# Two loads of the second slice moved to ScalarE's DMA queue, the third slice's loads held behind a wait

## The diff under test

ScalarE waits for `shifted_set` (GpSimd's identity) behind its preload of the activation table, and then issues the load of W's second slice and of part 0 of M2's second slice on its own queue, ahead of its casts. SyncE issues the first slices as before, then part 1 of M2's second slice, waits for the second half of W's first slice to land, and goes on with the third and fourth slices, x and the rest in the old order.

```diff
@@ SyncE @@
             for h, (a, b) in enumerate(W_HALF):
                 sp.dma_start(W_sb[:, 0, a:b], W_rows[0, :, a:b]).then_inc(ld_w_half[h], 16)
             load_m2_part(0, 1)
-            for q in range(1, Q):
+            load_m2_part(1, 1)
+
+            sp.wait_ge(ld_w_half[1], 16)
+            for q in range(2, Q):
                 sp.dma_start(W_sb[:, q, :], W_rows[q]).then_inc(ld_w[q - 1], 16)
                 for i in range(2):
                     load_m2_part(q, i)
@@ ScalarE @@
             def copy(dst, src):
 
                 return nc.scalar.copy(dst, src)
+
+            act.wait_ge(shifted_set, 1)
+            act.dma_start(W_sb[:, 1, :], W_rows[1]).then_inc(ld_w[0], 16)
+            a, b = PART[0]
+            act.dma_start(M2T_sb[:, 1, a:b], M2T_rows[1, :, a:b]).then_inc(ld_m2[1][0], 16)
 
             for q in range(Q):
                 for i, (a, b) in enumerate(PART):
```

## The program it belongs to

```python
def cond(x, language_ids, W, Wr, A, B):
    base = einsum('btd,od->bto', x, W)
    logits = einsum('btd,ed->bte', x, Wr) + LANG_BIAS * one_hot(language_ids)
    gates = softmax over the top 2 of logits, zero elsewhere
    h = einsum('btd,erd->bter', x, A)
    return base + 2.0 * einsum('bter,bte,eor->bto', h, gates, B)

def ffn(x, W_base, b_base, W_gate, W_thr, b_thr, A, B):
    base = einsum('bsd,od->bso', x, W_base) + b_base
    gate = softmax(x @ W_gate.T); thr = sigmoid(x @ W_thr.T + b_thr) / 8
    weights = relu(gate - thr), divided by its sum
    h = einsum('nd,erd->ner', x, A)
    return base + 2.0 * einsum('ner,ne,eor->no', h, weights, B)

out = x + ffn(cond(x, itok, W, Wr, A, B), W_base, b_base, W_gate, W_thr, b_thr, A2, B2)
```

## Where the time went without the edit

| | |
|---|---|
| time, median of 3 | 74.52 us (74.11 to 74.58) |
| the profiled execution's own time | 74.3 us |
| its span | 72.5 us |
| TensorE matmul busy | 69.1 us, 95% of the span |
| TensorE weight load busy | 62.5 us, 86% |
| VectorE busy | 44.8 us, 62% |
| ScalarE busy | 33.6 us, 46% |
| granted TensorE clock | 1.00 |
| read from HBM, written | 5.55 MB, 2.10 MB |

### Its profile

One profiled execution on the slowest core, in us unless ns is written; L12 is line 12 of the kernel. 1 busy time (PEld: TensorE's weight loads), 2 busy tenths in 40 slices (PEclk: granted clock), 3 DMA queues, 4 the chain that ended last, 5 costly groups with the idle time before them and its releaser, 6 DMA issues.

```text
span 72.5 us, 1211 instructions
## 1 busy us (share of the span) xinstructions
PE 69.1 (95%) x412; PEld 62.5 (86%) x412; DVE 44.8 (62%) x126; ACT 33.6 (46%) x89; POOL 10.6 (15%) x27
## 2 busy tenths in 40 slices
PE   5999999999999999999999999999999999999950
PEld 5589999999999999999868888888888888998840
DVE  2175998097910998894088995897793256303560
ACT  5322452668747610728991089649918950000000
POOL 2200000000399200006000060033008000000000
PEclk9999999999999999999999999999999999999999
DMA  0798999999500000000000000000000022720374
GB/s 3 230 294 236 359 338 368 381 350 312 193 6 0 0 0 0 0 14 0 0 5 0 0 0 0 0 0 0 0 0 0 9 111 92 270 106 0 146 270 163
DMA packets 6533, 7.71 MB, mean 106 GB/s; under 512 B 768, under 2 KB 4864, under 8 KB 6528
## 3 DMA queue, kind: packets, MB, share of 16 engines
q1 hardware_dynamic: 6528, 7.65, 31.8%
HBM read 5.55 MB, written 2.10 MB: 105 GB/s over the span
## 4 chain that ended last, share of the span: by engine, by line
PE 95%; DVE 1%; issue 0%
PE bank L392 67%; PE bank L407 21%; PE bank L495 3%; PE bank L414 2%; PE bank L402 2%; DVE xT_sb L758 1%
## 5 line engine op out<-in xcount | busy, mean ns | idle before, releaser
L392 PE MATMUL bank<-F_hi,xT_hi 128*128 128x274 f32 (+2 forms) x68 | 22.6, 332 | 0.0
L392 PE MATMUL bank<-F_lo,xT_hi 128*128 128x274 f32 (+2 forms) x68 | 22.4, 330 | 0.0
L392 PE MATMUL bank<-F_hi,xT_lo 128*128 128x274 f32 (+2 forms) x68 | 22.4, 329 | 0.0
L392 PEld LDWEIGHTS bank<-F_hi,xT_lo 128*128 128x128 f32 x68 | 12.8, 188 | 1.1
L392 PEld LDWEIGHTS bank<-F_hi,xT_hi 128*128 128x128 f32 x68 | 12.8, 188 | 1.0
L392 PEld LDWEIGHTS bank<-F_lo,xT_hi 128*128 128x128 f32 x68 | 12.8, 188 | 1.0
L732 DVE TENSOR_TENSOR xT_sb<-bank,b_sb 128x512 f32<-128x512 f32 x7 | 4.7, 689 | 8.0 <-PE bank L392 8.0
L407 PE MATMUL bank<-M2T_hi,W_lo 128*128 128x240 f32 (+1 forms) x32 | 9.3, 317 | 0.0
L288 ACT COPY hgT<-W_sb 32x128 f32<-32x128 f32 x24 | 7.1, 297 | 4.5 <-DVE W_sb L671 4.0
L288 ACT COPY M2T_sb<-W_sb 32x128 f32<-32x128 f32 x24 | 7.1, 297 | 3.8 <-DVE W_sb L671 3.2
L407 PE MATMUL bank<-M2T_lo,W_hi 128*128 128x240 f32 (+1 forms) x32 | 8.8, 320 | 0.0
(11 more groups left out here) (89 smaller groups left out, 93.4 us busy)
## 6 DMA issues: line engine op xcount, KB each, us to landing
xT_sb<-in_xT_dram SPq DMA_DIRECT2D x4, 512.0 KB, 7.8
out_dram<-xT_sb SPq DMA_DIRECT2D x7, 256.0 KB, 2.0
M2T_sb<-in_M2T_dram SPq DMA_DIRECT2D x4, 205.0 KB, 4.3
W_sb<-in_W_dram SPq DMA_DIRECT2D x3, 256.0 KB, 4.4
M2T_sb<-in_M2T_dram SPq DMA_DIRECT2D x4, 120.0 KB, 4.0
M1T_sb<-in_M1T_dram SPq DMA_DIRECT2D x1, 272.0 KB, 6.5
W_sb<-in_W_dram SPq DMA_DIRECT2D x2, 128.0 KB, 2.3
B_sb<-in_B_dram SPq DMA_DIRECT2D x1, 256.0 KB, 8.8
```

The costliest lines, as they stand in the source:

```text
L392: mm = nc.tensor.matmul(dst, lhsT, rhs, start=first and n == 0, stop=last and n == len(terms) - 1)
```

## Forecast, written ahead of the run

The prediction took TensorE to bound the kernel where the change acts, the first 8 us. Only 0.3 us of idle TensorE from shared DMA engines counted: 74.52 + 0.3 = 74.8 us, range 74.3 to 75.5.

## Timing with the edit

Run time went up by 0.98%.

The changed kernel took 75.28 us (median of 10 runs, 74.83 to 77.73), the kernel before 74.50 us (10 runs beside them, 74.10 to 74.85). The ratio is 1.0098, interval 1.0069 to 1.0126: slower by 0.7 to 1.3%, about 0.8 us. Runs over 1.5% above the fastest of the same kernel, here that of 77.73 us, are counted as slow and left out of every ratio. The profiled execution took 75.44 us with a span of 73.7 us, against 74.3 and 72.5.

A forecast was written before the change was run, and what follows sets the result against it.

The forecast's parts named there:

- An earlier second slice gains nothing, as it had 1.2 us of slack.: W's second slice: landed at 6.48, cast done at 6.91, first needed at 8.11, so an earlier landing gains nothing.
- ScalarE's issues hide: ScalarE's two issues, 0.43 us each, end about 2.9 against its first cast at 2.86: at most 0.1 us, hidden.
- issuing from two queues at once was the way to a much slower kernel: Issues hold each other up: first-slice casts start 0.5 to 0.7 us late, first matmul slips, about 75.6 us; no separate chance.
- SyncE's third slice goes out 0.2 us later through its wait, and that is hidden.: Third and fourth slices, issued some 0.2 us later, are hidden by TensorE's pace of 3.6 us for each slice.
- The new sharing makes the 205 KB late, and TensorE waits.: M2's first slice, wide part: half rate adds 0.7 us, landing near 5.45, cast done about 6.0, TensorE idle 0.3 us.
- Nothing later takes the loss back.: After the wide part of M2's first slice, the estimated 0.3 us of idle TensorE stays in the total.
- within 1%: Whole kernel: time within 1% of the kernel before, chance 0.70; slower by over 1% had 0.24, faster 0.06.

## Looking back

### Why the small loss was predicted in kind and its size was wrong

**The main cause.** The change made the kernel 0.8 us slower (74.50 to 75.28 us, ratio 1.0098, 1.0069 to 1.0126), because ScalarE's queue put 376 KB of the second slice, which TensorE first used at 8.11 us before the change, into the DMA engines beside the 205 KB of M2's first slice, the "wide part", which it used at 5.87. Those 205 KB, issued at the same 2.12 us in both kernels, landed at 6.54 instead of in time for a cast at 4.79, and TensorE stood idle for 1.51 us ahead of 7.15. With the two loads put back on SyncE's queue and SyncE's wait kept, the cast was back at 4.77 and the time at 74.48 us (ratio 1.0006, 0.9964 to 1.0048). With the loads moved and the wait left out, the ratio was 1.0036 (1.0000 to 1.0072): the moved loads are the cause, and by the two ratios SyncE's wait makes their loss larger, in a way that stays open.

**The rest of the time hangs on that landing alone.** Each row is the profiled execution of one kernel, "projection" is the part that forms W^T M2, and the last column is the execution's time minus the projection's end:

| kernel | cast of the 205 KB starts | first matmul on it | projection ends | time | behind it |
|---|---|---|---|---|---|
| before | 4.79 | 5.87 | 19.06 | 74.30 | 55.24 |
| SyncE's wait only | 4.77 | 6.22 | 19.41 | 74.40 | 54.99 |
| wait, 120 KB on ScalarE's queue | 5.51 | 6.10 | 19.39 | 74.35 | 54.96 |
| 376 KB on ScalarE's queue, no wait | 5.90 | 6.49 | 19.78 | 74.73 | 54.95 |
| the same, another run | 5.97 | 6.57 | 19.86 | 74.80 | 54.94 |
| the change | 6.57 | 7.15 | 20.48 | 75.44 | 54.96 |
| 376 KB ahead in one queue | 6.96 | 7.55 | 20.84 | 75.83 | 54.99 |

Where the cast starts at 5.5 or later, the matmul follows it by 0.58 to 0.60 us (the cast itself takes 0.54), and from there the projection takes 13.2 to 13.3 us in every row and the rest 54.94 to 54.99, with one exception below. A cast that is done before TensorE comes to it gains nothing more, and what is later than that is paid in full. The kernel that issued ScalarE's loads 2 us later is not in the table: its loss came behind the first slice.

**Point by point.**

- *An earlier second slice gains nothing, as it had 1.2 us of slack.* Right as far as the runs show. TensorE was continuous from 5.87 in the kernel before, and no kernel that brought the second slice forward was faster.
- *ScalarE's issues hide, and issuing from two queues at once was the way to a much slower kernel.* The first half was right: the issues ended at 2.81 and the cast began at 2.89 instead of 2.86. The feared slow issue did not come: they took 0.38 and 0.46 us beside SyncE's. That way's 75.6 us lie nearer to the measured 75.28 than the forecast does, but for another reason.
- *SyncE's third slice goes out 0.2 us later through its wait, and that is hidden.* It went out 0.2 us earlier (3.81 against 4.02), as W's first slice had landed by then and SyncE had two issues fewer ahead. The wait alone cost nothing (ratio 1.0006), but there it had nothing to hold. Beside the moved loads it was not harmless: without it the same loads cost a ratio of 1.0036 (1.0000 to 1.0072) and the 205 KB landed at 5.88, with it 1.0098 and 6.54. The two intervals barely touch. Why the wait adds to the loss stays open.
- *The new sharing makes the 205 KB late, and TensorE waits.* This was the right mechanism, and the step whose size failed. The prediction gave them half of the engines' rate while they last: 0.7 us more, a landing near 5.45 and 0.3 us of idle TensorE. Measured were 1.8 us more (6.57 against 4.79 at the cast), a landing at 6.54 and 1.51 us of idle time. What it left out is that a load lands in sixteen parts and counts as landed with the last. The first part and the eighth of the 205 KB came 0.64 and 0.72 us later than before (4.94 and 5.24 against 4.30 and 4.52), about the predicted 0.7; but the last came 1.8 us later (6.54 against 4.76), as the parts were now spread over 1.60 us instead of 0.46. Without SyncE's wait they were spread over 0.92 and 0.93 us (the last at 5.88 and 5.95). That the first parts fit the half rate may be luck: with 120 KB beside the load they came as late (4.90). Why the parts spread is not known.
- *Nothing later takes the loss back.* In the profiled pair something did: 7.15 - 5.87 is 1.28, the projection behind it took 0.14 more, and 0.28 came back in the part behind (55.24 against 54.96), which makes the 1.14 us between 74.30 and 75.44.
- *The forecast of 74.8 us* was thus 0.5 us low, from a loss put at 0.3 us that was 0.8. The range, to 75.5, held by its width, and "within 1%" by a hair (ratio 1.0098).

The Trainium skill, "DMA: Bandwidth & Descriptors", section "Issuing engines are not separate DMA queues", says that DMAs from the scalar, sync and gpsimd engines run on the same 16 DMA engines and interleave, and that several issuers only save the sequencer's time. The traces agree: nothing was gained by the second queue, and a load on the first became 1.8 us later through what was put on it. By the same page, section "Queues, rings and completion order", each DMA engine takes turns between the queues packet by packet, and completion is not in the order of issue. Read as equal turns this gives the half rate of the prediction; the landing at 6.54 was later than that, while ScalarE's 256 KB, issued 0.18 us ahead of the 205, were complete at 6.09 and its 120 KB, issued 0.23 behind, at 6.73. The measurements decide: equal shares are no safe estimate for when a load is complete.

**Why single runs scatter by half a microsecond.** The first matmuls come in pairs of 240 columns, 0.42 us a pair at first and 0.22 later. In these rows of the kernel before they reach the faster pace at 5.20:

```profile
4.41 0.63 PE L407 MATMUL bank<-M2T_lo,W_hi 128*128 128x240 f32 x2
4.83 0.53 PE L407 MATMUL bank<-M2T_hi,W_lo 128*128 128x240 f32 x2
5.20 0.38 PE L407 MATMUL bank<-M2T_hi,W_hi 128*128 128x240 f32 x2
5.42 0.38 PE L407 MATMUL bank<-M2T_lo,W_hi 128*128 128x240 f32 x2
```

And of the changed kernel, at 4.24:

```profile
3.88 0.52 PE L415 MATMUL bank<-M2T_hi,W_hi 128*128 128x240 f32 x2
4.24 0.39 PE L415 MATMUL bank<-M2T_lo,W_hi 128*128 128x240 f32 x2
4.46 0.47 PE L415 MATMUL bank<-M2T_hi,W_lo 128*128 128x240 f32 x2
```

480 columns in 0.42 us are about the pace of 1.2 GHz, and in 0.22 us that of 2.4. The windows give a granted clock of 1.00 (2.4 GHz) for the slow stretch too, but the clock's own record in the trace only begins where the pace changes: with the full clock from 5.11 us on in the kernel before, and from 3.99 in the changed one. With SyncE's wait only it begins at 5.84, and TensorE reached the wide part at 6.22 without waiting for anything. In one of the two profiles with 376 KB moved and no wait it begins at 6.51: TensorE came to the wide part at 6.57 and showed no idle time, although the load landed only at 5.95. The Trainium skill, "TensorE: Matmul & The Clock Gate", Part 1, says that this moment shifts from run to run, by half a microsecond to either side; the traces agree that it shifts, but from 3.85 to 6.51 us in kernels that start nearly alike, and the measurement decides. A late step hides a late load in part. That may be why the loss over many runs (0.8 us) is smaller than that of the profiled pair (1.14), whose changed kernel had the early step; this last link is argued from the traces and was not tested.

### What to carry to other kernels

Before moving a load to another engine's queue, find the load that the bound engine needs next and count the bytes that will be in flight beside it. 0, 120 and 376 KB beside a load of 205 KB moved its landing from about 4.75 to 5.49 and 6.54 us. Half of the rate for that load is too kind an estimate. Even with all of the other bytes taken as served first (at the 304 to 387 GB/s of the changed kernel's windows an estimated 0.3 to 0.4 us for 120 KB and 1.0 to 1.3 us for 376) the measured 0.7 and 1.8 us were more, and only the 1.1 to 1.2 us without SyncE's wait fit. Slack of the moved load is no gain, and where the bound engine never waits for a load, an early order can only harm.

### What the runs showed that was not expected

The part behind the projection took 54.94 to 54.99 us in the six profiles of changed kernels above and 55.24 in that of the kernel before. There a VectorE subtraction met GpSimd's. The timeline of the kernel before:

```profile
22.80 1.30 POOL L260 TENSOR_TENSOR W_hi<-B2T_sb,W_hi 128x512 fp32r<-128x512 f32 x1
...
23.50 1.69 DVE L580 TENSOR_TENSOR xT_lo<-xT_sb,xT_hi 128x1024 fp32r<-128x1024 f32 x1 [3.20 <-ACT xT_hi L288]
```

And of the kernel after:

```profile
22.24 1.30 POOL L263 TENSOR_TENSOR W_hi<-B2T_sb,W_hi 128x512 fp32r<-128x512 f32 x1
...
24.93 1.23 DVE L588 TENSOR_TENSOR xT_lo<-xT_sb,xT_hi 128x1024 fp32r<-128x1024 f32 x1 [3.24 <-ACT xT_hi L291]
```

The same subtraction takes 1.69 us where GpSimd runs beside it and 1.23 where it has finished. The Trainium skill, "GPSIMD Engine Reference", section "Specifications", lists GpSimd's SBUF interfaces as shared with VectorE, with contention for VectorE instructions that have two SBUF inputs; this subtraction has two, and the trace agrees. By the traces the 0.46 us then pass down VectorE's chain, and TensorE pays about 0.3 us of them around its small matmuls at 37.6 (eight in 1.18 us instead of 0.94). The other kernels escape the meeting, as their VectorE comes to this subtraction later and their GpSimd earlier (24.93 and 22.24 in the changed kernel), and this is probably where the 0.28 us came back. No run isolated this.
